# x ahead of all weight groups but two, two root chains, and VectorE's subtractions one step later

**Profiler page.** One profiled execution on the slowest core, in us unless ns is written; L12 is line 12 of the kernel. 1 busy time (PEld: TensorE's weight loads), 2 busy tenths in 40 slices (PEclk: granted clock), 3 DMA queues, 4 the chain that ended last, 5 costly groups with the idle time before them and its releaser, 6 DMA issues.

```text
span 110.7 us, 1772 instructions
## 1 busy us (share of the span) xinstructions
PE 80.9 (73%) x565; PEld 54.7 (49%) x566; DVE 84.9 (77%) x181; ACT 73.4 (66%) x119; POOL 75.8 (68%) x101
## 2 busy tenths in 40 slices
PE   0020739999840094769999999999973999999970
PEld 0010533534430083667566677675753777677740
DVE  0689999999988999999990496979769998504211
ACT  5003799998516986777264979967898689473420
POOL 4044800008998299999959469998799999999100
PEclk9999999999995555555569999999999999999999
DMA  2999999400000000000000000000000000012022
GB/s 55 381 360 309 383 377 403 190 9 0 0 6 0 0 0 0 0 0 0 0 9 3 0 0 0 0 0 6 3 0 0 0 0 6 27 67 87 7 95 95
DMA packets 4856, 7.97 MB, mean 72 GB/s; under 512 B 366, under 2 KB 2415, under 8 KB 4848
## 3 DMA queue, kind: packets, MB, share of 16 engines
q1 hardware_dynamic: 4848, 7.87, 19.9%
HBM read 6.82 MB, written 1.05 MB: 71 GB/s over the span
## 4 chain that ended last, share of the span: by engine, by line
PE 53%; DVE 24%; issue 9%; DMA 5%; ACT 5%; SPq 1%; DVEq 0%
PE fbank L738 10%; PE ebank L754 6%; DVE sbank L400 6%; PE abank L754 6%; PE abank L738 6%; PE tbank L721 6%; PE tbank L722 5%; DMA xs<-in_x 5%; DVE stats L339 3%; PE fbank L736 3%; DVE xs L348 2%; ACT big L581 2%; DVE zz L426 2%; DVE cs L426 2%; PE fbank L694 2%
## 5 line engine op out<-in xcount | busy, mean ns | idle before, releaser
L316 POOL TENSOR_TENSOR tt<-zz,big 128x512 f16<-128x512 f32 (+1 forms) x25 | 28.6, 1160 | 20.1 <-ACT big L581 20.0
L721 PE MATMUL tbank<-diag,tt 128*128 128x128 bf16 x166 | 26.5, 249 | 16.4 <-ACT w0t L599 9.1
L306 POOL TENSOR_SCALAR_AFFINE_SELECT diag<-amf 128x512 bf16<-128x512 f32 (+1 forms) x50 | 31.6, 656 | 3.8 <-DVE amf L409 3.8
L721 PEld LDWEIGHTS tbank<-diag,tt 128*128 128x128 f16 x166 | 18.3, 113 | 22.2 <-POOL tt L316 12.0
L722 PE MATMUL tbank<-diag,big 128*128 128x128 bf16 x166 | 26.6, 250 | 0.0
L581 ACT ACTIVATE big<-zz 128x1024 f16<-128x1024 f32 (+1 forms) x15 | 14.8, 984 | 9.5 <-DVE zz L426 9.5
L400 DVE TENSOR_REDUCE sbank<-w0s 128x8 f32<-128x1024 bf16 (+1 forms) x15 | 17.2, 1147 | 3.6 <-DMA w0s<-in_L_ffn_W 3.6
L722 PEld LDWEIGHTS tbank<-diag,big 128*128 128x128 f16 x166 | 18.9, 114 | 0.0
L316 POOL TENSOR_TENSOR tt<-cs,big 128x512 f16<-128x512 f32 (+1 forms) x15 | 16.2, 1093 | 2.5 <-ACT big L581 2.5
L581 ACT ACTIVATE big<-cs 128x1024 f16<-128x1024 f32 (+1 forms) x10 | 9.9, 993 | 3.1 <-DVE cs L426 3.1
L738 PE MATMUL fbank<-w0t,xt 128*128 128x512 f32 x32 | 11.4, 484 | 0.0
(11 more groups left out here) (96 smaller groups left out, 142.4 us busy)
## 6 DMA issues: line engine op xcount, KB each, us to landing
cs<-in_ctx SPq DMA_DIRECT2D x4, 512.0 KB, 7.9
w0s<-in_L_ffn_W SPq DMA_DIRECT2D x7, 256.0 KB, 8.7
w1s<-in_L_ffn_W SPq DMA_DIRECT2D x4, 448.0 KB, 9.2
xs<-in_x SPq DMA_DIRECT2D x2, 512.0 KB, 4.4
out<-xs SPq DMA_DIRECT2D x3, 256.0 KB, 2.0
out<-xs SPq DMA_DIRECT2D x2, 128.0 KB, 1.8
prow<-in_L_xattn_x_scale SPq DMA_DIRECT2D x2, 0.0 KB
prow<-in_L_xattn_x_zp SPq DMA_DIRECT2D x2, 0.0 KB
```

What stands on the lines that cost most here:

```text
L306: pool.affine_select(out=diag[:, u % DIAGS, 0:w, :], in_=src, compare_op=ALU.is_equal, fill=0.0, base=0, pattern=[[0, w], [-1, P]], channe ...
L316: pool.tensor_tensor(tt[:, g % BUFS, cols], ZZ[g % len(ZZ)][:, cols], big[:, g % BUFS, cols], ALU.subtract).then_inc(t_pool, 1)
L721: pe.matmul(dst, tt[:, q, cols], diag[:, u % DIAGS, c, :], start=True, stop=False)
```

**Timings so far.**

| | before |
|---|---|
| median of 3 runs | 112.23 us |
| the profiled execution: own time, span | 113.31 us, 110.7 us |
| mean granted TensorE clock | 0.892 |
| busy: TensorE matmul, VectorE, ScalarE, GpSimd | 80.9, 84.9, 73.4, 75.8 us |
| granted clock, 30 to 35 us, 35 to 55 us, 55 to 60 us, after | 0.86, 0.50, 0.76, 1.00 |
| VectorE busy of 5 us, from 15, 20, 25, 30 us | 4.97, 4.96, 5.00, 4.55 us |
| GpSimd busy of 5 us, from 10, 15, 20, 25, 30, 35, 40 us | 3.35, 0, 0, 4.66, 5.00, 2.53, 5.00 us |
| GpSimd's wait for `big` of ScalarE, in total | 22.5 us in 8 waits, longest 12.0 us |

**Computes.**

```python
def fake_quant(x, scale, zp):                       # xattn, on both operands
    q = jnp.clip(jnp.round(x / s + z), 0.0, 255.0)
    return (q - z) * s

def _quant_dequant_fp8(x):                          # per row and per chunk of 128
    amax = jnp.max(jnp.abs(xr), axis=-1, keepdims=True)
    scale = jnp.maximum(amax, 0.0001) / FP8_MAX
    q = (xr / scale).astype(jnp.float8_e4m3fn)
    return (q.astype(jnp.float32) * scale).reshape(M, K)

x = x + jnp.tanh(g_xattn[0]) * matmul(fake_quant(layernorm(x)), fake_quant(ctx))
Xd, W0d, W1d = (_quant_dequant_fp8(v) for v in (layernorm(x), W0, W1))
D = gelu(Xd @ W0d.T + bias0)                        # 512 x 1792, to bf16
E = _quant_dequant_fp8(D) @ W1d.T + bias1
x = x + jnp.tanh(g_ffn[0]) * E
```

**Modification.** The x groups become numbers 2 and 5, and TensorE's and ScalarE's work on groups 0 and 1 is put behind the attention. The layer norm after the attention is split in two chains of two tiles. VectorE takes part of the weight work of groups 1 to 4 out from before the attention's results and puts it between the two chains. Products start behind group 3, two in a slot. VectorE's subtraction of a group comes one loop step later, behind the next maximum. Context is loaded ahead of most of W0.

```diff
-    groups = w0[:6] + xg + w0[6:] + w1 + dg
+    groups = w0[:2] + xg[:1] + w0[2:4] + xg[1:] + w0[4:] + w1 + dg
...
-    JOBS = [(i, c, w) for c, w in COLS[:2] for i in (0, 1)]
-    JOBS += [(i, c, w) for c, w in COLS[2:] for i in (0, 1)]
-    JOBS += [(i, c, w) for c, w in COLS for i in (2, 3)]
+    JOBS = [(i, c, w) for t in range(0, TT, 2) for c, w in COLS[:2] for i in (t, t + 1)]
+    JOBS += [(i, c, w) for c, w in COLS[2:] for i in range(TT)]
...
-    slots = list(range(XG[0] + 1, XG[0] + 10))
-    jobs_at = {g: [n for n in range(len(JOBS)) if n * len(slots) // len(JOBS) == g - slots[0]] for g in slots}
+    jobs_at = {XG[0] + 1: [0, 1], XG[1]: [2, 3]}
+    jobs_at.update({XG[1] + 1 + n: [4 + 2 * n, 5 + 2 * n] for n in range(len(JOBS) // 2 - 2)})
+    W0_AT = [g for g in range(G) if groups[g][0] == "w0"]
-    ON_DVE = [XG[0], XG[1] + 1] + [g for g in range(XG[1] + 2, G) if groups[g][3] == QW]
+    ON_DVE = W0_AT[3::2] + [g for g in range(W0_AT[-1] + 1, G) if groups[g][3] == QW]
...
@@ sync: loads
-            sp.dma_start(w0s[:, 2:4, :], w0_d[:, 2:4, :]).then_inc(w0_in[1], 16)
             for n in range(2 * B):
                 b, part = ctx_half(n)
                 sp.dma_start(cs[:, b, part], ctx_d[:, b, part]).then_inc(ctx_sem[n], 16)
-                if n:
-                    k = n + 1
-                    sp.dma_start(w0s[:, 2 * k:2 * k + 2, :], w0_d[:, 2 * k:2 * k + 2, :]).then_inc(w0_in[k], 16)
+                if n == 1:
+                    sp.dma_start(w0s[:, 2:4, :], w0_d[:, 2:4, :]).then_inc(w0_in[1], 16)
...
@@ vector: before the attention's results divide(0), amax(1), floor_amax(1), invert(1) leave the x chain
                 if b == 0:
-                    divide(1)
+                    divide(0)
+            amax(1)
+            dve.wait_ge(tanh_ready, 1)
+            at_gain = mark(dve.tensor_scalar(att_gain[:, :], ss12, th[:, 0:1], None, ALU.mult))
+            floor_amax(1)
...
+            add_attention(0)
+            add_attention(1)
+            invert(1)
+            dve.wait_ge(x1_ready, 2)
+            spread(0)
+            last = spread(1)
...
+            for n in range(ROOT_STEPS):
+                root_step(slice(0, 2), n)
+            minus_mean(slice(0, 2))
+            divide(1)
             amax(2)
+            add_attention(2)
+            add_attention(3)
             floor_amax(2)
+            dve.wait_ge(x1_ready, TT)
+            spread(2)
+            invert(2)
+            last = spread(3)
+            divide(2)
...
+            amax(3)
+            for n in range(ROOT_STEPS):
+                root_step(slice(2, TT), n)
+            minus_mean(slice(2, TT))
+            floor_amax(3)
+            amax(4)
+            invert(3)
+            floor_amax(4)
...
-            for g in range(G):
+            for g in range(2, G):
...
                 if g + 3 < G and g + 3 not in XG:
                     amax(g + 3)
+                if g - 1 in ON_DVE:
+                    subtract(g - 1)
...
                 if g + 3 < G:
                     floor_amax(g + 3)
-                if g in ON_DVE:
-                    subtract(g)
...
@@ scalar
-            large(0)
...
-            move(0)
...
             move_q1(2)
             move_q1(3)
+            large(0)
+            sum_rows(1)
+            normalise(0)
+            normalise(1)
             large(1)
-            sum_rows(1)
-            for g in range(1, G + 1):
+            move(0)
+            large(2)
+            move(1)
+            normalise(2)
+            normalise(3)
+            for g in range(2, G + 1):
...
@@ tensor
-            turn(0)
...
-            pe.wait_ge(op_ready, 2)
...
-            turn(1)
-            for g in range(2, G):
+            for g in range(G):
                 turn(g)
                 for n in jobs_at.get(g, ()):
                     first(n)
```

More of the change, by code:

```diff
@@ L76, in gated_ffn @@
     COLS = [(c, min(UNIT, IC - c)) for c in range(0, IC, UNIT)]
-    JOBS = [(i, c, w) for c, w in COLS[:2] for i in (0, 1)]
-    JOBS += [(i, c, w) for c, w in COLS[2:] for i in (0, 1)]
-    JOBS += [(i, c, w) for c, w in COLS for i in (2, 3)]
+    JOBS = [(i, c, w) for t in range(0, TT, 2) for c, w in COLS[:2] for i in (t, t + 1)]
+    JOBS += [(i, c, w) for c, w in COLS[2:] for i in range(TT)]
     unit_at = {u[0:2] if u[0] in ("w0", "x") else u: first_unit[g] + j for g in range(G) for j, u in enumerate(units[g])}
-    slots = list(range(XG[0] + 1, XG[0] + 10))
-    jobs_at = {g: [n for n in range(len(JOBS)) if n * len(slots) // len(JOBS) == g - slots[0]] for g in slots}
-    ON_DVE = [XG[0], XG[1] + 1] + [g for g in range(XG[1] + 2, G) if groups[g][3] == QW]
+    jobs_at = {XG[0] + 1: [0, 1], XG[1]: [2, 3]}
+    jobs_at.update({XG[1] + 1 + n: [4 + 2 * n, 5 + 2 * n] for n in range(len(JOBS) // 2 - 2)})
+    W0_AT = [g for g in range(G) if groups[g][0] == "w0"]
+    ON_DVE = W0_AT[3::2] + [g for g in range(W0_AT[-1] + 1, G) if groups[g][3] == QW]
     SLICES = [1 if g in ON_DVE else 2 for g in range(G)]
-    X1_AT = {1: [0, 1], 2: [2, 3]}
-    NORM_AT = 3
     SECOND_AT = {D0 + 2 * i + 4: i for i in range(TT) if D0 + 2 * i + 4 <= G}
@@ L265, in _ @@
                 sp.dma_start(cs[:, b, part], ctx_d[:, b, part]).then_inc(ctx_sem[n], 16)
-                if n:
-                    k = n + 1
-                    sp.dma_start(w0s[:, 2 * k:2 * k + 2, :], w0_d[:, 2 * k:2 * k + 2, :]).then_inc(w0_in[k], 16)
-            for n in range(2 * B + 1, IC // 2):
+                if n == 1:
+                    sp.dma_start(w0s[:, 2:4, :], w0_d[:, 2:4, :]).then_inc(w0_in[1], 16)
+            for n in range(2, IC // 2):
                 sp.dma_start(w0s[:, 2 * n:2 * n + 2, :], w0_d[:, 2 * n:2 * n + 2, :]).then_inc(w0_in[n], 16)
@@ L451, in _ @@
             spread(2)
-            divide(0)
             last = spread(3)
-            amax(1)
             dve.wait_ge(dve_step, last)
@@ L465, in _ @@
                 root_step(slice(0, TT), n)
-            floor_amax(1)
             dve.reciprocal(rs[:, 1:2], S2)
@@ L476, in _ @@
                 root_step(slice(0, TT), n)
-            invert(1)
             dve.tensor_scalar(corner[:, 1:2], row, nf[:, 0:1], None, ALU.mult)
@@ L499, in _ @@
                 if b == 0:
-                    divide(1)
+                    divide(0)
[3 more added lines that the diff above has]
+            floor_amax(1)
+            dve.wait_ge(dve_step, at_gain)
+            add_attention(0)
[4 more added lines that the diff above has]
+            last = spread(1)
+            dve.wait_ge(dve_step, last)
+            gather(0)
+            root_at[0] = gather(1)
+            for n in range(ROOT_STEPS):
+                root_step(slice(0, 2), n)
+            minus_mean(slice(0, 2))
+            divide(1)
             amax(2)
+            add_attention(2)
+            add_attention(3)
             floor_amax(2)
-            for g in range(G):
-                tiles = X1_AT.get(g, ())
+            dve.wait_ge(x1_ready, TT)
[3 more added lines that the diff above has]
+            divide(2)
+            dve.wait_ge(dve_step, last)
+            gather(2)
+            root_at[0] = gather(3)
+            amax(3)
[7 more added lines that the diff above has]
+            for g in range(2, G):
                 if g + 3 < G and g + 3 not in XG:
                     amax(g + 3)
+                if g - 1 in ON_DVE:
+                    subtract(g - 1)
                 if g + 2 < G:
                     invert(g + 2)
-                if 1 < g + 1 < G:
+                if g + 1 < G:
                     divide(g + 1)
@@ L515, in _ @@
                     floor_amax(g + 3)
-                if g in ON_DVE:
-                    subtract(g)
[L518 to L534, removed]
+            if G - 1 in ON_DVE:
+                subtract(G - 1)
             for i in range(TT - 1):
@@ L570, in normalise @@
             def normalise(i):
-                act.wait_ge(norm_ready, 1)
+                act.wait_ge(norm_ready, i // 2 + 1)
                 act.activation(xb[:, i, :], xs[:, i, :], ACT.Identity, scale=rstd[:, i:i + 1],
@@ L622, in _ @@
             lift_ctx(1)
-            move(0)
             move_q1(0)
             move_q1(1)
+            sum_rows(0)
             quant_ctx(2)
-            sum_rows(0)
             quant_ctx(3)
@@ L632, in _ @@
             move_q1(3)
+            large(0)
+            sum_rows(1)
+            normalise(0)
+            normalise(1)
             large(1)
-            sum_rows(1)
-            for g in range(1, G + 1):
+            move(0)
[4 more added lines that the diff above has]
+            for g in range(2, G + 1):
                 if g >= MOVE_FIRST:
                     move(g - 1)
-                if g == NORM_AT:
-                    for i in range(TT):
-                        normalise(i)
                 if g + 1 < G:
                     large(g + 1)
-                if 2 <= g < MOVE_FIRST:
+                if 3 <= g < MOVE_FIRST:
                     move(g - 1)
@@ L713, in turn @@
```

(2 more changed lines are left out.)

**Predicted.** GpSimd was taken to bound the kernel from 25 to 103 us, with VectorE at nearly its pace; +3.6 us at group 14 less about 1.5 us of later pauses gave +2.1 us, hence 114.3 us, range 110.3 to 117.6.

**Outcome.** New time over old: 1.068, so slower.

The changed kernel took 119.53 us (median of 4 runs, 119.42 to 120.43), against 112.23 us: 1.068 times the time before, 95% interval 1.062 to 1.075. Single executions of these kernels fall into two groups some 3% apart (111.39 to 116.29 us for the kernel before in one series), and ratios are formed within the faster group; where too few runs fell into it, median and fastest run are told and no ratio.

What follows compares the result with a forecast made beforehand.

Steps and rivals of the forecast that it cites:

- the first two tiles of x come about 2.5 us earlier: VectorE's and ScalarE's work before the quantised x shrinks, so its first two tiles are ready about 2.5 us earlier, at 20.5 us.
- the first product moves from 51 to about 44 us: On TensorE the first FFN product moves from group 8 to group 3, from 51 us to about 44 us.
- groups 1, 2 and 3 start at 28.5, 34 and 40 us on GpSimd: GpSimd's early groups: group 1 at about 28.5 us instead of 25.34, group 2 at 34 us, group 3 at 40 us.
- VectorE's idle time was put at 5 us: VectorE stands idle for some 5 us between the quantised x and the first attention result.
- the second chain at 2.3 us: VectorE pays a second root chain of about 2.3 us.
- Some 5 us behind: GpSimd's delay after the front: group 3 at 40 us, where group 4 began at 38 us before; some 5 us behind.
- GpSimd, 5 us behind, catches up 1.4 us: Later pauses of 5 us between 56 and 80 us give part back; group 14 comes at about 75 us, against 71.38 before.
- the products hold ScalarE: Two FFN products a slot cost 2.9 us beside a 0.9 us transpose, holding ScalarE, hence group 14, until about 75 us.
- from there 31.5 us go to the end as before, less up to 2 us: From group 14 to the end of group 24: 31.5 us as before, less up to 2 us of pauses.
- VectorE's later subtraction needs no term in the sum: VectorE's subtraction one loop step later was given no cost or gain in the predicted sum.
- a sum of +2.1 us: The whole kernel's predicted change: +3.6 us less about 1.5 us, or 2.1 us slower.
- one term of +3.6: GpSimd's predicted delay at group 14, about 75 us against 71.38 us before, entered in the sum as +3.6 us.

**Why the direction was right and the size wrong.**

**What decided.** The pipeline rounds 25 groups of operands, numbered 0 to 24; the products of the first FFN matmul stand behind the transposes of some of them, each such place being a slot. The main cause is where these products stand: in the changed kernel behind group 3 and groups 5 to 11, in a new order, where the kernel before has them behind groups 7 to 15. In the changed kernel with VectorE's idle time filled by two maxima, putting the products back to their old order and slots took the time from 1.065 of the kernel before (119.13 us) to 1.008 (113.08 us). That is 5.7% of the time before, of a loss of 6.8%. The density of two in a slot isn't the cause by itself: the old placement has it too in seven of nine slots, and the kernel before with two in every one of eight slots took 110.47 and 111.55 us in two of six runs (the four others 115.3 to 116.1, and the kernel before 111.39 to 116.29 beside it). The x-first front of VectorE, which I had named as the main cause after seeing the result, delays GpSimd by 9.1 us at group 3, but nearly all of that is made up later if the products don't stand in the way: with the products back and 2.3 us of VectorE's work moved into its idle time, group 3 still started 6.5 us late (38.65 against 32.17 us) and group 14 only 0.6 us late (71.95 against 71.38 us).

**The mechanism, from the traces.** GpSimd needs about 3 us a group. Before each it needs ScalarE's multiplication of that group (`big`), and ScalarE's GELUs of the products stand ahead of that in program order. A slot with two products costs TensorE 2.9 us beside a transpose of 0.9 us, 3.8 us in all, in either placement. In the changed kernel the first two products came while GpSimd was already being starved by the front, and at the lower clock (2.00 us of chain instead of 1.12 for four matmuls, granted clock 0.50). So GpSimd waited 2.78 us ahead of group 6, and about 1 us ahead of each of groups 10, 11 and 12: 6.1 us in five waits between groups 5 and 14. With the idle time filled and the products still early these waits were the same, 6.1 us; with the products back there was none between these groups. There the first product began 10.5 us later (54.47 against 43.92 us), at full clock, and ScalarE was 2.0 us ahead of GpSimd when the long slots began to reach it (the `big` of group 10). That the reserve is what absorbed them is my reading of the trace; no run changes it alone. Later TensorE had only transposes and idled: 4.4 us busy of ten between 80 and 90 us, where the kernel before had 7.6. First one engine waits, then the other; neither works more than before (TensorE 81.5 against 80.9 us, GpSimd 76.0 against 75.8). Between the filled kernel with early products and the one with late products, group 14 differs by 5.4 us on GpSimd (77.33 and 71.95 us), though the second had started group 3 0.8 us later.

The Trainium skill, "PSUM — Partial Sum Buffer", section "Engine vs sequencer instructions", states that ScalarE's, VectorE's and GpSimd's queues are strict FIFO. The trace agrees: VectorE's division for group 6 ended at 49.3 us, and ScalarE took it at 53.01 us, behind the two GELUs.

**The steps of the prediction.**

- That the first two tiles of x come about 2.5 us earlier: right in size; the first attention result, the nearest row, came 2.2 us earlier (21.65 against 23.81 us).
- That the first product moves from 51 to about 44 us: it moved to 47.33 us. VectorE's division of group 4 and ScalarE's `big` behind it came ahead of the copy of turned x that TensorE waited for (44.81 us).
- That groups 1, 2 and 3 start at 28.5, 34 and 40 us on GpSimd: right within 1.3 us (29.70, 34.92, 41.23 us). VectorE's idle time was put at 5 us and was 3.95, the second chain at 2.3 us and took that. "Some 5 us behind" was 6.9 us at group 4 and 5.9 us at group 5 (47.42 against 41.52 us).
- That GpSimd, 5 us behind, catches up 1.4 us in the pauses of about 5 us that the kernel before has from group 10 on, so that group 14 starts at about 75 us, 3.6 us later than before: this is the step that failed. That the products hold ScalarE was named, its price was not: group 14 started at 80.78 us, 9.4 us later. Of the missing 5.8 us, 0.9 stood already at group 5. The other 4.9 are that GpSimd lost 3.5 us from group 5 to group 14 instead of catching up 1.4. Of the 3.5, 3.3 came in the one step from group 5 to group 6, with the wait of 2.78 us behind the two slow products, for which the sum had no term. From there to group 14 the delay stayed between 8.8 and 10.4 us: the waits at groups 10 to 12 took the place of the pauses of before, and nothing came back. With the products in their old place 3.9 us did come back between groups 7 and 14 (from 4.5 us late, 52.17 against 47.67, to 0.6).
- That from there 31.5 us go to the end as before, less up to 2 us: right, 8.0 us of delay were left of 9.4 at group 24, so 1.4 us came back.
- That VectorE's later subtraction needs no term in the sum: right; with it put back the kernel took 120.88 us, no less than the changed kernel's 119.53.

So a sum of +2.1 us stood against a measured +7.3 us in the median (8.0 us of span in the profiled runs), by one term of +3.6 that was +9.4.

**What stays open.** Start and order of the products were only undone together, and the clock of the first two products changed with them: they took 5.1 us in the early place and 2.9 us in the late one, so up to 2.2 us of the 5.4 us at group 14 may be the clock's. The wait at group 6 and the others are told apart by the trace alone. In the kernel before, the new order with the later subtraction cost some 5 us (116.91 and 117.15 us in two runs of four), and the trace shows VectorE waiting 6.66 us for the end of the first tile; the changed kernel has no such wait. With the products put back and the idle time not filled, three of four runs took 117.4 to 118.3 us and one 113.89 us, so what the front is worth by itself isn't settled better than between 2 and 6 us in that kernel; with the filled idle time all that is left of the change costs 0.8% (0.4 to 1.2%).

**What to carry to other kernels.**

Where two pipelines share an in-order engine, place the second one's work where the first still has finished steps in reserve; slots of the same length, 3.8 us against a step of 3 us, made GpSimd wait 6.1 us up to group 14 in one place here and not at all in another. Work that is pulled forward is paid by one engine now and idled away by the other later. A delay at the front of a pipeline is worth what is left of it at the end: follow it through the later pauses before it is put into the sum. Give the wait at each junction its own term, and price a pulled-forward matmul at the clock that the rows show for that stretch.

**What the runs showed of the hardware.**

A gain on GpSimd can be lost in part to TensorE's clock. With VectorE's idle time filled, TensorE was busy 8.15 us of ten from 70 to 80 us and 5.70 us of ten from 80 to 90 us; the granted clock of that second stretch was 0.57, a mixture of the level of 1.2 GHz and that of 2.4 GHz. The first eight matmuls of the second product then took 3.65 us in the chain, against 2.07 us for the same eight in the changed kernel without that edit. These 1.6 us are nearly the difference between the 4.0 us by which GpSimd's start of group 24 came earlier and the 2.3 us by which the span was shorter. The page of the Trainium skill "TensorE: Matmul & The Clock Gate", "Part 1: The HAM clock gate", says that the throttled clock is the default and activity releases it. The trace agrees with the second half: from 90 to 95 us TensorE was busy throughout at granted clock 0.50, and from 95 us on it had 1.00. The first half isn't seen here: in the first 10 us, with 0.59 us of matmuls, the profile gives 1.00.
